# Plain fp32 products for the prologue of a decoder layer, in place of three products of rounded parts

## The edit

- Every projection and product of the prologue becomes one plain fp32 product (`whole_product`), so that the rounded parts of the weights, of the context and of the intermediate results go; only the output projection `wo`, the experts and the routing keep their parts. Results are copied out of PSUM once.
- For batch 0, the two halves of xT, selfY, selfS, selfPT, selfO and x2T lie in banks of their own (HALVES), and one half is copied by ScalarE and the other by VectorE (`copy_half`). wqk, selfV and the queries of batch 0 are made half by half as well.
- The masking of dead rows moves from the rotary tables of the queries (a product of `alive_b` on TensorE and the two tables cos_q, sin_q on VectorE) to the scale of the second layer norm.
- The orders of all engines up to step 12 of the heads are written out anew, with the first 12 `scores` and 4 `scoresT` among them. Of the `keep_warm` products the 21 at the start stay, and 6 that stood later in the prologue and 19 among the first steps become 4.

```diff
-WARM = {"warm0": 21, "warm1": 2, "warm2": 1, "warm3": 3}
-RAMP_WARM = [0, 2, 2, 2, 2, 2, 2, 2, 1, 2, 1, 1]
...
-BEFORE = [("warm0", 0), ("wqk", 0), ("xT", 0), ("selfY", 0), ("warm1", 0), ("selfS", 0), ("selfV", 0), ("selfPT", 0),
-          ("xT", 1), ("warm2", 0), ("selfO", 0), ("keys", 0), ("keys", 1), ("selfY", 1), ("alive", 0), ("x2T", 0),
-          ("queries", 0), ("second_queries", 0), ("maskT", 0), ("selfS", 1), ("selfV", 1), ("values", 0), ("warm3", 0),
-          ("selfPT", 1)]
...
+BEFORE = [("warm", 21),
+          ("wqk.0", 0),
+          ("xT", 0),
+          ("wqk.1", 0),
+          ("selfY", 0),
+          ("selfS", 0),
+          ("selfV.0", 0),
+          ("xT", 1),
+          ("selfPT", 0),
+          ("selfV.1", 0),
+          ("selfO", 0),
+          ("keys", 0),
+          ("selfY", 1),
+          ("x2T", 0),
+          ("queries.0", 0),
+          ("keys", 1),
+          ("maskT", 0),
+          ("queries.1", 0),
+          ("selfS", 1),
+          ("values", 0),
+          ("selfV", 1),
+          ("selfPT", 1),
+          ("scores", 0),
+          ("scores", 1),
+          ("selfO", 1),
+          ("scores", 2),
+          ("scores", 3),
+          ("values", 1),
+          ("warm", 3),
+          ("warm", 1),
+          ("scores", 4),
+          ("scores", 5),
+          ("max", 0),
+          ("x2T", 1),
+          ("scores", 6),
+          ("scores", 7),
+          ("queries", 1),
+          ("scores", 8),
+          ("scoresT", 0),
+          ("max", 1),
+          ("scoresT", 1),
+          ("scores", 9),
+          ("scores", 10),
+          ("scoresT", 2),
+          ("scoresT", 3),
+          ("scores", 11)]
...
+HALVES = ("xT", "selfY", "selfS", "selfPT", "selfO", "x2T")
...
-        wqk = parts("wqk", [P, C, D])
-        wT = parts("wT", [P, 5, C, D])
+        wqk = sb("wqk", [P, C, D])
+        whole = [sb(f"weight{i}", [P, C, D]) for i in range(4)]
+        wo = parts("wo", [P, C, D])
...
+            def copy_out(name, b):
+
+                ready(act, name, b)
+                taken(a.copy(sides[name][b][:], W(name, b)[:]), name, b)
+
+            def copy_half(name, j):
+
+                ready(act, f"{name}.{j}", 0)
+                taken(a.copy(sides[name][0][:, j], W(f"{name}.{j}", 0)[:, 0]), f"{name}.{j}", 0)
+
+            def scale_wqk(c):
+                ready(act, f"wqk.{c}", 0)
+                taken(a.activation(wqk[:, c], W(f"wqk.{c}", 0)[:, 0], ACT.Copy, scale=INV_SQRT_D), f"wqk.{c}", 0)
...
-            def turned_masks():
-                ready(dve, "alive", 0)
-                dve.wait_ge(loaded["cos"], 16)
-                dve.wait_ge(loaded["sin"], 16)
-                v.tensor_tensor(cos_q[:], cos_k[:], W("alive", 0)[:, 0, :], ALU.mult)
-                taken(v.tensor_tensor(sin_q[:], sin_k[:], W("alive", 0)[:, 0, :], ALU.mult), "alive", 0)
...
+                if l == 1:
+                    dve.wait_ge(mask_made, 3)
+                    v.tensor_tensor(live_rs[:, b], rs0[:, n, 0:T], alive[:], ALU.mult)
...
+                    scale = live_rs[:, b, t:t + 1] if l == 1 else guess[t]
+                    last = v.tensor_scalar(rstd[:, n, t:t + 1], nw[:, n, 1, t:t + 1], 1.5, scale, ALU.add, ALU.mult)
...
+            def copy_half(name, j):
+
+                ready(dve, f"{name}.{j}", 0)
+                taken(v.tensor_copy(sides[name][0][:, j], W(f"{name}.{j}", 0)[:, 0]), f"{name}.{j}", 0)
...
-            split_out("xT", 0)
-            moments(0, 1)
-            split_out("selfY", 0)
-            normalise(0, 1)
-            self_maximum(0)
-            split_out("selfV", 0)
-            split_out("selfPT", 0)
-            split_out("xT", 1)
-            add_self_attention(0)
-            moments(1, 0)
-            find_alive()
-            normalise(1, 0)
-            turn_keys(0, 0)
-            split_out("selfY", 1)
-            split_out("x2T", 0)
-            turn_keys(0, 1)
-            turned_masks()
-            pair_first_queries(0)
-            turn_first_queries(0)
-            mix_first_queries(0)
-            sum_first_queries(0)
-            pair_first_queries(1)
-            split_first_queries(0)
-            turn_first_queries(1)
-            mix_first_queries(1)
-            sum_first_queries(1)
-            split_first_queries(1)
-            self_maximum(1)
-            turn_keys(1, 0)
-            split_out("selfV", 1)
-            turn_keys(1, 1)
-            split_out("selfPT", 1)
...
+            zero_late(0)
+            moments(0, 0)
+            normalise(0, 0)
+            copy_half("xT", 0)
+            moments(0, 1)
+            copy_half("selfY", 1)
+            normalise(0, 1)
+            self_maximum(0)
+            find_alive()
+            copy_half("selfPT", 0)
+            zero_late(1)
+            add_self_attention(0)
+            moments(1, 0)
+            normalise(1, 0)
+            turn_keys(0, 0)
+            copy_half("x2T", 1)
+            pair_first_queries(0)
+            turn_first_queries(0)
+            mix_first_queries(0)
+            sum_first_queries(0)
+            turn_keys(0, 1)
+            split_first_queries(0)
+            pair_first_queries(1)
+            mix_first_queries(1)
+            turn_keys(1, 0)
+            turn_first_queries(1)
+            sum_first_queries(1)
+            self_maximum(1)
+            turn_keys(1, 1)
+            head_max(0)
+            split_first_queries(1)
+            head_max(1)
+            add_self_attention(1)
+            head_max(2)
+            moments(1, 1)
+            head_max(3)
+            normalise(1, 1)
+            head_max(4)
+            head_max(5)
+            head_max(6)
+            head_max(7)
+            pair_queries(1)
+            head_max(8)
+            head_max(9)
+            head_max(10)
+            head_max(11)
...
+            def whole_product(ps, left, right):
+
                 for m in range(2):
                     for c in range(C):
-                        last = t_.matmul(ps[:, m], raw_qk[0][:, c, m * P:(m + 1) * P], raw_qk[1][:, c, :],
+                        last = t_.matmul(ps[:, m], left[:, c, m * P:(m + 1) * P], right[:, c, :], start=c == 0,
+                                         stop=c == C - 1)
+                return last
+
+            def half_product(name, m, left, right):
+
+                begin(pe, f"{name}.{m}", 0)
+                for c in range(C):
+                    last = t_.matmul(W(f"{name}.{m}", 0)[:, 0], left[:, c, m * P:(m + 1) * P], right[:, c, :],
+                                     start=c == 0, stop=c == C - 1)
+                last.then_inc(work_ready[BANK[f"{name}.{m}", 0]], 1)
+
+            def halves_product(name, left, right, wait_for):
+
+                for m in range(2):
+                    begin(pe, f"{name}.{m}", 0)
+                for c in range(C):
+                    for source in wait_for:
+                        copied(pe, f"{source}.{c}", 0)
+                    for m in range(2):
+                        last = t_.matmul(W(f"{name}.{m}", 0)[:, 0], left[:, c, m * P:(m + 1) * P], right[:, c, :],
                                          start=c == 0, stop=c == C - 1)
-                return last
+                        if c == C - 1:
...
-                    pe.wait_ge(ctx_split, C)
                     wk = weight(WK)
-                    last = accumulate(ps[:].rearrange("p b t -> p (b t)"),
-                                      [([w[:, c, b * P:(b + 1) * P] for w in wk], [x_[:, c, :] for x_ in ctxT])
-                                       for c in range(C)])
+                    for c in range(C):
+                        pe.wait_ge(ctx_loaded[c], 16)
+                        last = t_.matmul(ps[:].rearrange("p b t -> p (b t)"), wk[:, c, b * P:(b + 1) * P], ctxT[:, c, :],
+                                         start=c == 0, stop=c == C - 1)
...
-                if step < len(RAMP_WARM):
-                    keep_warm(RAMP_WARM[step])
```

More of the change, by code:

```diff
@@ new lines @@
+BEFORE_BANK = {("wqk.0", 0): 4,
+               ("xT.0", 0): 6,
+               ("xT.1", 0): 2,
+               ("wqk.1", 0): 3,
+               ("selfY.0", 0): 2,
+               ("selfY.1", 0): 1,
+               ("selfS.0", 0): 6,
+               ("selfS.1", 0): 0,
+               ("selfV.0", 0): 1,
+               ("selfPT.0", 0): 2,
+               ("selfPT.1", 0): 0,
+               ("selfV.1", 0): 6,
+               ("xT", 1): 5,
+               ("selfO.0", 0): 1,
+               ("selfO.1", 0): 5,
+               ("keys", 0): 1,
+               ("selfY", 1): 5,
+               ("x2T.0", 0): 3,
+               ("x2T.1", 0): 6,
+               ("queries.0", 0): 0,
+               ("queries.1", 0): 6,
+               ("keys", 1): 2,
+               ("maskT", 0): 4,
+               ("selfS", 1): 3,
+               ("selfV", 1): 5,
+               ("values", 0): 4,
+               ("selfPT", 1): 3,
+               ("selfO", 1): 5,
+               ("values", 1): 4,
+               ("max", 0): 4,
```

(194 more changed lines are left out.)

208 lines of the change are left out of this document (77 added, 131 removed).

## The program it belongs to

```python
def reference(x, ctx, mask, Wq1, Wk1, Wv1, wq, wk, wv, wo, w1, b1, w2, b2, centroids, w_route):   # 16 batches, S=D=256
    n = layernorm(x); s = (n Wq1^T)(n Wk1^T)^T / 16
    x = x + softmax(s) (n Wv1^T)                          # self-attention, one head of 256
    q, k, v = heads(layernorm(x) wq^T), heads(ctx wk^T), heads(ctx wv^T)   # 16 heads of 16
    x = x + softmax(where(mask == 0, -1e9, rope(q) rope(k)^T / 4)) v @ wo^T
    return x + top2_gated_experts(layernorm(x))           # 8 experts of 128, gelu
```

## Where the time went without the edit

| what | before |
|---|---|
| median of 3 runs | 122.74 us (122.51 to 122.83) |
| profiled execution: its time, its span | 122.61 us, 120.3 us on the core of the page |
| PE busy | 109.7 us (91%), 866 matmuls |
| DVE busy | 87.7 us (73%) |
| ACT busy | 67.5 us (56%) |
| POOL busy | 57.3 us (48%) |
| granted TensorE clock | 1.000 on seven cores, 0.998 on one |

### Profiler output for the unedited kernel

One profiled execution on the slowest core, in us unless ns is written; L12 is line 12 of the kernel. 1 busy time (PEld: TensorE's weight loads), 2 busy tenths in 40 slices (PEclk: granted clock), 3 DMA queues, 4 the chain that ended last, 5 costly groups with the idle time before them and its releaser, 6 DMA issues.

```text
span 120.3 us, 2591 instructions; the slowest of 8 cores (119.1 to 120.5 us)
## 1 busy us (share of the span) xinstructions
PE 109.7 (91%) x866; PEld 89.5 (74%) x866; DVE 87.7 (73%) x372; ACT 67.5 (56%) x136; POOL 57.3 (48%) x82
## 2 busy tenths in 40 slices
PE   7967989978699969999989999999999999999991
PEld 2435778867588748687677686965979999999990
DVE  5675837999797998996696897677245799457941
ACT  4006797161454875575784756477557884167810
POOL 8636999647299360677039660048600387000000
PEclk9999999999999999999999999999999999999999
DMA  2899997002698970040541301300000000001102
GB/s 42 216 231 285 318 195 185 22 3 72 150 156 146 160 104 7 4 133 2 181 131 38 139 5 33 143 1 3 5 0 0 0 5 0 0 0 52 40 0 87
DMA packets 8012, 9.91 MB, mean 82 GB/s; under 512 B 1152, under 2 KB 6496, under 8 KB 8000
## 3 DMA queue, kind: packets, MB, share of 16 engines
q1 hardware_dynamic: 7584, 9.36, 32.5%
q10 hardware_dynamic: 416, 0.39, 1.4%
HBM read 6.02 MB, written 0.52 MB: 54 GB/s over the span
## 4 chain that ended last, share of the span: by engine, by line
PE 41%; DVE 23%; issue 12%; ACT 2%; DVEq 0%; ACTq 0%
DVE scores_ps L1058 8%; PE scores_ps L1438 5%; DVE maxima L1058 4%; PE scores_ps L1252 4%; PE scoresT_ps L1252 4%; PE pv_ps L1489 3%; PE work_ps L1438 3%; PE work_ps L1268 3%; PE scoresT_ps L1438 2%; PE work_ps L1252 2%; PE scoresT_ps L1473 2%; PE scoresT_ps L1476 2%; PE pv_ps L1309 1%; PE work_ps L1243 1%; PE scoresT_ps L1268 1%
## 5 line engine op out<-in xcount | busy, mean ns | idle before, releaser
L1058 DVE CUSTOM_DVE_ANT_0 scores_ps<-scores_ps,maskN 128x256 f32<-128x256 f32 x64 | 25.4, 450 | 4.9 <-issue 4.5
L757 ACT ACTIVATE probs<-scoresT_ps 128x512 f32<-128x512 f32 x32 | 18.7, 598 | 10.8 <-PE scoresT_ps L1476 9.7
L1473 PE MATMUL scoresT_ps<-qstack,kstack 79*128 79x256 f32 (+1 forms) x64 | 17.8, 343 | 0.3 <-ACT probs L757 0.3
L1476 PE MATMUL scoresT_ps<-maskT,ident_b 128*128 128x256 bf16 x64 | 16.8, 284 | 0.0
L1454 PE MATMUL scores_ps<-kstack,qstack 79*128 79x256 f32 (+1 forms) x64 | 15.3, 323 | 0.0
L1309 PE MATMUL pv_ps<-const-bfloat16-1.0 128*128 128x512 bf16 x46 | 14.1, 422 | 0.8 <-PEq L1581 0.8
L1473 PEld LDWEIGHTS scoresT_ps<-qstack,kstack 79*128 79x128 f32 (+1 forms) x64 | 12.6, 196 | 1.0 <-issue 0.4
L1454 PEld LDWEIGHTS scores_ps<-kstack,qstack 79*128 79x128 f32 (+1 forms) x64 | 9.8, 191 | 2.7 <-issue 2.1
L501 POOL TENSOR_TENSOR rs<-var,power_c 128x2 f32<-128x2 f32 x6 | 4.2, 700 | 13.7 <-DVE var L925 13.7
L1058 DVE DVE_READ_ACCUMULATOR2_ANT maxima<- 128x1 f32 x64 | 9.0, 140 | 0.0
L1489 PE MATMUL pv_ps<-probs,vals 128*32 128x256 f32 x128 | 8.6, 385 | 0.0
(11 more groups left out here) (302 smaller groups left out, 317.7 us busy)
## 6 DMA issues: line engine op xcount, KB each, us to landing
raw_experts<-in_w SPq DMA_DIRECT2D x4, 512.0 KB, 3.7
kstack<-rope SPq DMA_DIRECT2D x12, 128.0 KB, 4.3
probs<-in_weights SPq DMA_DIRECT2D x5, 256.0 KB, 7.8
qstack<-rope SPq DMA_DIRECT2D x6, 128.0 KB, 3.1
qstack<-probs SPq DMA_DIRECT2D x5, 128.0 KB, 3.5
xr<-in_x SPq DMA_DIRECT2D x2, 256.0 KB, 6.6
vals<-in_ctxT SPq DMA_DIRECT2D x2, 256.0 KB, 8.8
out_dram<-xr SPq DMA_DIRECT2D x4, 128.0 KB, 1.7
```

The costliest lines, as they stand in the source:

```text
L757: a.activation(probs[:, i % NPROBS], scoresT_ps[i % 2][:], ACT.Exp, scale=INV_SQRT_DK).then_inc(probs_ready, 1)
L1058: last = v.tensor_tensor_reduce(ps, ps, maskN[:, t], 1.0, LOWEST, ALU.add, ALU.max, maxima[:, b, t, h:h + 1])
L1473: t_.matmul(scoresT_ps[i % 2][:, t], kstack[0:STACK_END[b], h, t * P:(t + 1) * P], qstack[0:STACK_END[b], b, h, :], start=True, stop=False)
L1476: last = t_.matmul(scoresT_ps[i % 2][:, t], ident_b[:], maskT[:, t], start=False, stop=True)
```

## Expected

VectorE was taken as the bound from about 24 us, batch 0's chain before that. 3.7 us less 0.35, plus 1.3 in front, made 4.6; less 1.5 for waits on TensorE, 3.1: 119.6 us, range 117.9 to 121.9.

## Timing with the edit

New time over old: 1.0071, so slower.

The changed kernel takes 123.78 us as a median of 9 runs, the kernel before 122.74 us of 9 on the same chip; the ratio is 1.0071 with a 95% interval of 1.0045 to 1.0096. So it is slower by 0.9 us, where 3.1 us less had been forecast. Its profiled execution took 123.81 us.

What follows compares the result with a forecast made beforehand.

Steps and rivals of the forecast that it cites:

- five rests and two table products leave VectorE behind 24 us, 3.7 us on the bound engine: Behind 24 us, five rests and both table products leave VectorE, giving 3.7 us, less 0.35 us for a new half copy.
- gave 1.5 back: 1.5 us taken off the 4.6 us sum, since VectorE without its rests would wait for TensorE, whose load has not shrunk.
- a plain product costs 0.4 us more than one of three parts, 5.7 us in all, and the removed warming products pay for most of it: Fourteen products on TensorE, 0.4 us longer each, 5.7 us in all; 21 removed warming products return about 0.23 us each.
- removing the warming products costs nothing, unless the clock falls: 21 of 25 warming products leave TensorE, about 0.23 us each; a fallen clock where they stood appears only in the counter-case.
- counter-case: TensorE becomes the bound with its added time on the path, or the clock falls: about 124 us; slower given 0.10.
- the front gains 1.3 us by parallel half copies: Ahead of 24 us, four 0.59 us copies become two parallel ones of about 0.4; net of longer products, about 1.3 us.
- from step 12 on the work is the same, so what is gained ahead of it reaches the end: From step 12 of the heads the work is unchanged, so the whole 3.1 us gain should reach the end.

## Looking back

### Why the forecast of 3.1 us less was wrong

The main cause: a product in plain fp32 takes TensorE 1.73 us and one of three rounded parts 1.44, and with fourteen of them TensorE became the bound engine where VectorE had been. That alone costs 1.6 us, and the new orders added two more losses, one to the granted clock and one to a wait for the mask. In ratios to the kernel before, counted from a kernel with none of the three: 0.9793 with the plain products cut to the old length, seven warming products put back and the mask's reduction moved; 0.9926 with the products at full length; 0.9999 with the reduction ahead of the copy of selfPT as well; 1.0071 with the clock's loss too, which is the changed kernel. So the good in the change is 2.1% (1.6 to 2.6 by its interval), or 2.5 us, and it loses 1.6, 0.9 and 0.9 us again. The last two shares depend on the order in which they are taken: with the clock still falling, the moved reduction brought 0.48% and not 0.73%.

**The step: five rests and two table products leave VectorE behind 24 us, 3.7 us on the bound engine.** They left: from 24 to 36 us VectorE's busy time fell from 10.28 to 8.16 us on one core. The step to a gain failed. The forecast took 3.35 us off for it, after a new half copy, and gave 1.5 back, which leaves 1.85. From the transposes of the second layer norm to the first product of probabilities and values the kernel before takes 28.95 us, the changed kernel at full clock 29.37, and with the plain products cut to the old length 28.20. So VectorE's relief, with all else that the change does there, was worth 0.75 us and not 1.85 even without TensorE's added length, and with it 0.4 us were lost. In the part up to the first scores TensorE was busy for 8.43 of 10.76 us before and is busy for 10.16 of 10.77 now, while VectorE went from 9.90 to 7.46 and idles 2.22 us ahead of those scores. The forecast had compared the two engines' busy shares before the change, 7.65 against 6.91 of 8 us, and the room between them was 0.7 us in 8. Part of TensorE's new load is a product of the keys, 1.7 us, that the new order moved into this part. Its own cost is not known, nor is it shown what holds the kernel at 28.20 us once the products are short; that the transfers which stack keys and queries are the next wait of the first scores is argued and not shown.

**The step: a plain product costs 0.4 us more than one of three parts, 5.7 us in all, and the removed warming products pay for most of it.** The price was over-estimated: it is 0.29 us each and 4.1 in all. The one plain product before the change, from which it was read, took 1.83 us from start to start on its core; those of the changed kernel stand 1.73 us apart. The balance was the wrong idea. The removed warming products among the first heads had stood at least in part in waits of TensorE, as seven of them put back there cost no time, while much of the new work stands ahead of the first scores, where TensorE has hardly a wait left. With the fourteen products cut by 0.29 us each, the kernel got 1.6 us faster.

**The step: removing the warming products costs nothing, unless the clock falls.** The sum had no term for a fall. The forecast had it only in its counter-case, of about 124 us, which it gave one chance in ten: TensorE becomes the bound, or the clock falls. Both came, and the time was 123.8 us. On five of eight cores the clock was halved for some 3.5 us; on one of them TensorE had worked 2.1 of the 4 us before, and one product of the queries then took 2.97 us in place of 1.62. With seven warming products put back into TensorE's waits, every core of the profiled execution kept full clock and the ratio went from 1.0071 to 0.9999. In four of ten executions one or two cores still fell.

**The step: the front gains 1.3 us by parallel half copies.** The mechanism was right, as far as the rows tell: from the first product to the second layer norm's transposes the median core needs 0.95 us less. But this part varies. With warming products added behind it and nothing changed in it, it gained 0.2 us. In the two kernels with the mask's reduction moved it gained 1.75 and 1.45. The reduction is what the new order of VectorE places ahead of a copy on the chain; the diff shows that line's move, and the forecast didn't ask when the mask is there. On the slowest core TensorE idled 2.57 us for it. Moved behind the statistics, the way from the first product to the product of probabilities and values of the self-attention took 8.8 us in place of 9.8, and with the clock restored the move was worth 0.73%.

**The step: from step 12 on the work is the same, so what is gained ahead of it reaches the end.** This held: from the first product of probabilities and values of the cross attention to the end, all kernels take about 66.3 us. It held for the losses as well.

### What to carry to other kernels

Before work is taken off the bound engine, write down the load of the next one after the change: the gain is at most the room between them, less what the change adds there. A wait that is hoisted in one engine's order is charged to everything behind it, so ask of each moved instruction when its input arrives. Warming products that stand in waits of TensorE can be free as time, as the seven here were, and worth a clock; whoever removes them should replace the activity and not only balance the microseconds.

### What the runs showed of the hardware

- The clock's fall isn't a function of the program alone. Ahead of the same product of the queries, TensorE of core 2 in the changed kernel worked 2.2 us of four, hardly more than the 2.1 of core 1, and kept its clock:

```profile
41.00:42.00 1.00, 0.68 (x4) 0.41 (x4) 1.00 (x4) 1.00 (x3) 1.00 (x3) 1.00 1.11 138
42.00:43.00 1.00, 0.04 (x1) 0.00 (x0) 0.96 (x8) 0.28 (x2) 1.00 (x1) 1.00 1.18 142
43.00:44.00 1.00, 0.61 (x5) 0.51 (x6) 1.00 (x7) 0.64 (x2) 1.00 (x1) 1.00 1.13 166
44.00:45.00 1.00, 0.90 (x7) 0.64 (x6) 0.78 (x6) 0.83 (x3) 0.20 (x1) 1.00 0.98 124
```

  In other executions of the same kernel between five and all eight cores show a mean under 0.995. The time is that of the slowest core, so a fall on one or two can cost as much as on many: with seven warming products put back, the four of ten executions in which one or two cores showed 0.983 to 0.986 took 123.50 to 124.19 us, the others 122.29 to 122.88.
- A plain fp32 product of 256 columns costs 1.20 times the three fp32r products that can stand in for it (1.73 against 1.44 us).
